# Causal linear attention with routed experts: scores in halves of 64 keys, two heads stacked on the partitions, the mask on diagonal blocks alone

**Profiler page.** How to read it: one execution, slowest core, us unless ns; L and a number is a source line. 1 busy time by engine, 2 the same in 40 slices (tenths; PEclk the granted TensorE clock), 3 DMA queues, 4 the chain that set the end, 5 groups by cost and what they waited for, 6 DMA issues and landing times.

```text
span 432.5 us, 9805 instructions
## 1 busy us (share of the span) xinstructions
PE 373.2 (86%) x3446; PEld 293.8 (68%) x3446; DVE 330.6 (76%) x878; ACT 206.0 (48%) x347; POOL 232.6 (54%) x295
## 2 busy tenths in 40 slices
PE   3696979999989989999999999996169999999980
PEld 0553657777767767677776777875059999788970
DVE  6573694999999999899998979989817676566730
ACT  1765243664564573572572572335226555344510
POOL 4333133293483583574475364372167888888664
PEclk9999899999999999999998998999569999999996
DMA  8201400703503513322420440538178888886444
GB/s 246 96 0 24 149 2 8 199 2 107 176 25 105 163 38 106 127 70 74 135 93 3 133 120 2 186 114 275 55 194 245 205 190 192 225 226 125 64 50 49
DMA packets 40869, 49.72 MB, mean 115 GB/s; under 512 B 6409, under 2 KB 33034, under 8 KB 40834
## 3 DMA queue, kind: packets, MB, share of 16 engines
q1 hardware_dynamic: 33666, 36.55, 26.8%
q0 software_dynamic: 7168, 12.72, 14.9%
HBM read 31.84 MB, written 17.42 MB: 114 GB/s over the span
## 4 chain that ended last, share of the span: by engine, by line
PE 43%; DVE 26%; issue 10%; POOL 7%; DMA 6%; ACT 5%; POOLq 1%; DVEq 0%; SPq 0%
DVE sT L1632 6%; PE quad L1117 6%; PE bank L1042 5%; PE bank L1147 5%; PE bank L1064 4%; DVE kcum L1598 4%; POOL out L701 4%; PE bank L1175 3%; DMA xg<-token_rows,tok_i 3%; POOL xg L690 2%; DVE stat L1577 2%; PE bank L1391 2%; PE quad L1042 2%; PE bank L1393 2%; PE bank L1392 2%
## 5 line engine op out<-in xcount | busy, mean ns | idle before, releaser
L1632 DVE TENSOR_TENSOR sT<-quad,causal 128x1024 f32<-128x1024 f32 x64 | 74.5, 1204 | 0.7 <-PE quad L1117 0.7
L701 POOL DMA_INDIRECT out<-x,tok_i x32 | 52.5, 1640 | 16.3 <-issue 8.2
L1117 PE MATMUL quad<-q_bd,kT 32*128 32x256 f32 x512 | 46.5, 408 | 12.1 <-DVE sT L1632 10.9
L690 POOL DMA_INDIRECT xg<-token_rows,tok_i x32 | 35.1, 1097 | 24.7 <-DVE tok_i L1920 13.3
L1117 PEld LDWEIGHTS quad<-q_bd,kT 32*128 32x128 f32 x512 | 27.1, 184 | 26.0 <-DVE sT L1632 18.8
L613 POOL TENSOR_TENSOR x<-x_sb,bo_g 128x256 f32<-128x256 f32 x32 | 22.3, 728 | 36.3 <-DVE in_slot L1769 21.8
L956 ACT ACTIVATE in_hi<-quad 128x512 fp32r<-128x512 f32 x32 | 19.1, 598 | 40.6 <-PE quad L1393 40.2
L1147 PE MATMUL bank<-sT,v_pad 128*32 128x128 f32 x1024 | 38.3, 291 | 0.0
L1391 PE MATMUL bank<-w_hi,in_hi 128*128 128x256 f32 x128 | 37.1, 290 | 0.3 <-DVE in_lo L1936 0.3
L1936 DVE SCALAR_TENSOR_TENSOR in_lo<-quad,in_hi 128x512 fp32r<-128x512 f32 x32 | 22.0, 691 | 18.7 <-ACT in_hi L956 18.7
L1393 PE MATMUL bank<-w_lo,in_hi 128*128 128x256 f32 x128 | 36.2, 283 | 0.0
(11 more groups left out here) (227 smaller groups left out, 969.4 us busy)
## 6 DMA issues: line engine op xcount, KB each, us to landing
x_sb<-x SPq DMA_DIRECT2D x8, 512.0 KB, 4.0
out<-x SPq DMA_DIRECT2D x8, 512.0 KB, 4.0
token_rows<-mod_all SPq DMA_DIRECT2D x8, 512.0 KB, 4.4
w_sb<-w1T SPq DMA_DIRECT2D x8, 512.0 KB, 5.0
w_sb<-w2T SPq DMA_DIRECT2D x8, 512.0 KB, 4.7
token_rows<-h SPq DMA_DIRECT2D x7, 528.0 KB, 3.1
rden<-rden_rows SPq DMA_DIRECT2D x56, 64.0 KB, 2.6
mod_all<-mod_rows SPq DMA_DIRECT2D x8, 384.0 KB, 4.9
```

The lines of the kernel that those rows point to most:

```text
L690: gp.indirect_dma_start(out=xg[q][:, t, :], out_offset=None, in_=rows, in_offset=bass.IndirectOffsetOnAxis(ap=tok_i[:, 0, at:at + 1], axis=0),
L701: gp.indirect_dma_start(out=out_rows, out_offset=bass.IndirectOffsetOnAxis(ap=tok_i[:, 1, at:at + 1], axis=0), in_=y_sb[q][:, t, :], in_of ...
L1117: last = mm(quad[:, r, k * 2 * P:(k + 1) * 2 * P].rearrange("p (s i) -> p s i", s=2), kT[b.p][at, k, tok(t)], q_bd[b.p][at, k, :, tok(t)], ...
L1632: v.tensor_tensor(sT[t % 2][:, 8 * a:8 * (a + 1), :].rearrange("p (r s) i -> p r (s i)", s=2), quad[:, 2 * a:2 * a + 2, :].rearrange("p r ...
```

**Timings so far.**

| | us |
|---|---|
| timed runs, median of 3 (lowest to highest) | 436.19 (436.03 to 438.6) |
| profiled execution, span from first to last instruction | 432.5 |
| TensorE matmul busy in the span | 373.2 (86%) |
| TensorE weight load busy | 293.8 (68%) |
| VectorE busy | 330.6 (76%) |
| ScalarE busy | 206.0 (48%) |
| GpSimd busy | 232.6 (54%) |
| mean granted TensorE clock | 0.955 |

**Computes.**

```python
# h = layernorm(x) * (1 + ca) + sa                    per batch
q = phi(h @ Wq.T + bq); k = phi(h @ Wk.T + bk); v = h @ Wv.T + bv      # phi = elu + 1
def step(carry, inp):                                 # one chunk of 128 tokens, one head
    S, z = carry
    qi, ki, vi = inp
    scores = jnp.einsum('bqd,bkd->bqk', qi, ki)
    scores = jnp.where(mask, scores, jnp.zeros((), scores.dtype))      # mask = tril(128 x 128)
    num = jnp.einsum('bqk,bkd->bqd', scores, vi) + jnp.einsum('bqd,bde->bqe', qi, S)
    kcum = jnp.cumsum(ki, axis=1) + z[:, None, :]
    den = jnp.sum(qi * kcum, axis=-1, keepdims=True)
    out = num / den
    return ((S + jnp.einsum('bkd,bke->bde', ki, vi), z + ki.sum(axis=1)), out)
x = x + ga * (out @ Wo.T + bo)
# then: h = layernorm(x) * (1 + cb) + sb; router, top 2 of 8 experts, capacity 512;
# relu(tokens @ W1.T) @ W2.T, weighted, added back at the tokens' rows
```

**Patch.**

- The scores of a tile are made in two halves `c` of 64 keys. The weights are `k_bd`, where the keys of two heads stand side by side, each with the other head's rows zero, so the output partitions hold 64 keys of one head and 64 of the other. Half 0 has 128 query columns, half 1 has 64: the block of keys 64..127 with queries 0..63 is not made.
- VectorE masks only the diagonal 64x64 blocks: 128x512 for each instruction, where it was 128x1024. ScalarE copies the block below the diagonal (`lower`), after VectorE has masked the same banks. The scores of the next tile and the numerator now wait for ScalarE.
- The numerator contracts over both heads of a pair at once with `v_bd`, with 128 or 64 columns. It needs `v` in that layout; ScalarE evicts `v` into `v_tok` in two instructions for each batch (four before), and four DMAs for each batch move it to `v_bd`.
- ScalarE spreads `k` where it spread `q`. The columns of `wvT` are permuted on the host, and the state update reads `v_tok` with a stride.

```diff
+        k_bd = [first(f"k_bd{p}", [P, KH, SUBS, 2, SUB]) for p in range(2)]
+        sT = [first(f"sT{r}", [P, GROUPS, KH, 3, SUB]) for r in range(2)]
+        v_tok = [first(f"v_tok{p}", [P, TILES, 2, P]) for p in range(2)]
+        v_bd = [first(f"v_bd{p}", [P, SUBS, 2, P]) for p in range(2)]
...
+        def quad_pairs(a):
+            return quad[:, 2 * a:2 * a + 2, :].rearrange("p r (k c i) -> p r k c i", k=KH, i=SUB)
...                                                       # SyncE
+            def v_by_heads(b):
+                if isinstance(b.n, int):
+                    wait(sp, S["zero_v"], 2)
+                sp.wait_ge(S["v_on"], 2 * (b.n + 1))
+                for half in range(2):
+                    for s in range(2):
+                        sp.dma_start(v_bd[b.p][s * SUB:(s + 1) * SUB, half:SUBS:2, s, :],
+                                     v_tok[b.p][half * SUB:(half + 1) * SUB, :, s, :]).then_inc(v_bd_on[b.p], 16)
...                                                       # step: after den_by_rows(front)
+                if front:
+                    v_by_heads(front)
...                                                       # ScalarE
+            def lower(b, t):
+                for a in range(2):
+                    act.wait_ge(S["masked"], 2 * (TILES * b.n + t) + a + 1)
+                    act.activation(sT[t % 2][:, 2 * a:2 * a + 2, :, 1, :], quad_pairs(a)[:, :, :, 1, :], ACT.Copy)\
+                        .then_inc(S["lower_on"], 1)
             def front_v(b, r):
                 act.wait_ge(S["v_mm"], 2 * b.n + V_ORDER.index(r) + 1)
-                for t in range(2):
-                    act.activation(v_pad[b.p][:, 2 * r + t, :, 0:4:3, :],
-                                   V_BANK[r][:, t * D:(t + 1) * D]
-                                   .rearrange("p (a b c) -> p a b c", b=2, c=HD), ACT.Copy)\
-                        .then_inc(S["v_on"], 1)
+                wait(act, v_bd_on[b.p], 16 * 4 * b.h)
+                act.activation(v_tok[b.p][:, 2 * r:2 * r + 2, :, :],
+                               V_BANK[r][:, :].rearrange("p (t s i) -> p t s i", t=2, s=2), ACT.Copy)\
+                    .then_inc(S["v_on"], 1)
...                                                       # ScalarE's step
                     high_h(front, 1)
+                if attend:
+                    lower(attend, 0)
+                if front:
                     act.wait_ge(S["h_mm"], KH * front.n + 2)
                     high_h(front, 0)
                     front_h(front, 0)
+                if attend:
+                    lower(attend, 1)
+                if front:
                     exp_q(front, 1)
...
                 if front:
-                    spread_q(front)
+                    spread_k(front)
                     front_kt(front, 0)
+                if attend:
+                    lower(attend, 2)
                 if route:
                     route_e(route)
+                if attend:
+                    lower(attend, 3)
...                                                       # TensorE, scores
                 for k in range(KH):
-                    for r in range(GROUPS):
-                        if k == 0 and r % 2 == 0:
-                            wait(pe, S["masked"], 2 * (TILES * b.n + t) - 1 + r // 2)
-                        at = slice(ROWS32 * r, ROWS32 * (r + 1))
-                        last = mm(quad[:, r, k * 2 * P:(k + 1) * 2 * P].rearrange("p (s i) -> p s i", s=2),
-                                  kT[b.p][at, k, tok(t)], q_bd[b.p][at, k, :, tok(t)], start=True, stop=True)
+                    for c in range(2):
+                        for r in range(GROUPS):
+                            if k == 0 and c == 0 and r % 2 == 0:
+                                wait(pe, S["lower_on"], 2 * (TILES * b.n + t) - 1 + r // 2)
+                            at = slice(ROWS32 * r, ROWS32 * (r + 1))
+                            to = slice((4 * k + 2 * c) * SUB, (4 * k + 2 * c + 2 - c) * SUB)
+                            last = mm(quad[:, r, to], k_bd[b.p][at, k, 2 * t + c, :, :],
+                                      qT[b.p][at, k, t * P + c * SUB:(t + 1) * P], start=True, stop=True)
...                                                       # TensorE, numerator
-                for h in range(HPH):
-                    head = k * HPH + h
-                    at = 32 * (h // 2)
-                    pair = v_pad[b.p][:, t, head // 2, :, :].rearrange("p a b -> p (a b)")
-                    last = mm(o_bank[at:at + 32, k * P:(k + 1) * P], pair[:, 32 * (h % 2):32 * (h % 2) + 32],
-                              sT[t % 2][:, 4 * (h // 2) + 2 * k + h % 2, :], start=(t == 0 and h % 2 == 0), stop=(h % 2 == 1),
-                              skip_group_check=True)
+                for c in range(2):
+                    for r in range(GROUPS):
+                        two_heads = v_bd[b.p][:, 2 * t + c, :, :].rearrange("p s i -> p (s i)")
+                        last = mm(o_bank[ROWS32 * r:ROWS32 * (r + 1), k * P + c * SUB:(k + 1) * P],
+                                  two_heads[:, k * GROUPS + r:2 * P:HPH],
+                                  sT[t % 2][:, r, k, 2 * c:2 + c, :].rearrange("p c i -> p (c i)"),
+                                  start=(t == 0 and c == 0), stop=(c == 1), skip_group_check=True)
...                                                       # TensorE, state update
+                by_head = v_tok[b.p][:, t, :, :].rearrange("p s (d k r) -> p k r s d", k=KH, d=HD)
...                                                       # VectorE
-                    v.tensor_tensor(sT[t % 2][:, 8 * a:8 * (a + 1), :].rearrange("p (r s) i -> p r (s i)", s=2),
-                                    quad[:, 2 * a:2 * a + 2, :].rearrange("p r (k c) -> p (r k) c", k=KH),
-                                    causal[:, :, :].rearrange("p s i -> p (s i)").unsqueeze(1)
-                                    .to_broadcast([P, 4, 2 * P]), ALU.mult).then_inc(S["masked"], 1)
+                    v.tensor_tensor(sT[t % 2][:, 2 * a:2 * a + 2, :, 0:3:2, :].rearrange("p r k c i -> p (r k) c i"),
+                                    quad_pairs(a)[:, :, :, 0:3:2, :].rearrange("p r k c i -> p (r k) c i"),
+                                    causal_sub[:, :].unsqueeze(1).unsqueeze(1)
+                                    .to_broadcast([P, 2 * KH, 2, SUB]), ALU.mult).then_inc(S["masked"], 1)
```

More of the change, by code:

```diff
@@ L35 @@
 ROWS32 = 32
+SUB = P // 2
+SUBS = SEQ // SUB
 GROUPS = P // ROWS32
@@ L121, in adaln_kernel @@
         head_sum = sb("head_sum", [P, KH, HEADS])
-        causal = sb("causal", [P, 2, P])
+        causal = sb("causal", [P, P])
+        causal_sub = sb("causal_sub", [P, SUB])
         odd_head = sb("odd_head", [P, 1])
@@ L205, in first @@
             return first_ctx.enter_context(nc.sbuf_tensor(name, shape, dt))
-        q_bd = [first(f"q_bd{p}", [P, KH, 2, SEQ]) for p in range(2)]
+        k_bd = [first(f"k_bd{p}", [P, KH, SUBS, 2, SUB]) for p in range(2)]
         kT = [first(f"kT{p}", [P, KH, SEQ]) for p in range(2)]
@@ L215, in adaln_kernel @@
         rden = [first(f"rden{p}", [P, KH, SEQ]) for p in range(2)]
-        sT = [first(f"sT{r}", [P, HEADS, P]) for r in range(2)]
-        v_pad = [first(f"v_pad{p}", [P, TILES, HEADS // 2, 4, HD]) for p in range(2)]
+        sT = [first(f"sT{r}", [P, GROUPS, KH, 3, SUB]) for r in range(2)]
+        v_tok = [first(f"v_tok{p}", [P, TILES, 2, P]) for p in range(2)]
+        v_bd = [first(f"v_bd{p}", [P, SUBS, 2, P]) for p in range(2)]
         qT = [first(f"qT{p}", [P, KH, SEQ]) for p in range(2)]
@@ L247, in adaln_kernel @@
         wmod_sb = [qT[0], qT[1], kT[1]]
-        flat = [sT[r][0:BATCH, :, :].rearrange("b h i -> b (h i)") for r in range(2)]
+        all_flat = [sT[r][:, :, :, :, :].rearrange("b r k c i -> b (r k c i)") for r in range(2)]
+        flat = [all_flat[r][0:BATCH, :] for r in range(2)]
         mod_sb = flat[0][:, 0:MODS * D].rearrange("b (m d) -> b m d", m=MODS)
@@ L253, in adaln_kernel @@
         mod_sign = flat[1][:, 2 * D:4 * D].rearrange("b (m d) -> b m d", m=2)
-        bv_wide = sT[1][:, HEADS - KH:HEADS, :]
+        bv_wide = all_flat[1][:, 4 * D:5 * D].rearrange("p (k i) -> p k i", k=KH)
         two = [ctx.enter_context(nc.psum_tensor(f"bank{i}", [P, 512], F32)) for i in range(2)]
@@ L337, in adaln_kernel @@
         gathered = [[sem(f"gathered{q}_{t}") for t in range(SLOT_TILES)] for q in range(2)]
+        v_bd_on = [sem(f"v_bd_on{p}") for p in range(2)]
         SMALL = 18
@@ L549, in _ @@
             gp.memset(ident[:, :], 0.0).then_inc(S["ident_on"], 1)
-            gp.memset(causal[:, :, :], 1.0).then_inc(S["mask_on"], 1)
+            gp.memset(causal[:, :], 1.0).then_inc(S["mask_on"], 1)
             gp.memset(same_head[:, :], 1.0).then_inc(S["mask_on"], 1)
@@ L557, in _ @@
             gp.wait_ge(S["mask_on"], 2)
-            gp.affine_select(out=causal[:, :, :], in_=causal[:, :, :], compare_op=ALU.is_ge, fill=0.0,
```

(75 more changed lines are left out.)

2 lines of the change are left out of this document (1 added, 1 removed).

**Effect.** Slower: a run takes 5.0% more time than it did.

The changed kernel takes 458.7 us (median of 4; 455.39 to 465.62) where the kernel before takes 436.11 us beside it: a ratio of 1.0495, with a 95% interval of 1.0434 to 1.0557. All ratios in this document leave out executions that took over 1.5% longer than the fastest of the same kernel, and so can differ a little from the quotient of the medians. The profiled execution of the changed kernel has a span of 453.7 us, 21.2 us more than before.

What follows compares the result with a forecast made beforehand. TensorE and VectorE limited attention together; VectorE would stop limiting and TensorE stay. About 1 us a batch, plus a little in the first batches and the tail, made -6 us: 430 us, range 421 to 444.

Steps and rivals of the forecast that it cites:

- VectorE's mask at 670 ns and 34 us given back: Attention masks on VectorE: 512 columns take about 670 ns each; all 64 give back 34 us, over 4 us a batch.
- ScalarE's 64 copies add 24 us and are absorbed by its idle time: ScalarE in attention: 64 copies of 256 columns at 380 ns add 24 us, absorbed by an engine with 45% idle time.
- the exception, an in-order stream that makes TensorE wait: ScalarE's copies are absorbed except where its in-order stream makes TensorE wait for one; no size was given.
- TensorE's scores cost what they did, with twice the records and 0.75 of the columns: Scores on TensorE: streaming falls to 0.75, but 32 loads of 54 ns take 1.7 us a tile, as now: no gain.
- The numerator loses 0.1 to 0.2 us a tile: Numerator on TensorE: 32 records of 35 ns a tile keep their count; some 0.1 to 0.2 us a tile may go.
- The copies of v have several us before the numerator needs them: DMAs of v: they have several us before the numerator on TensorE needs their data.
- The sum, at most 2 us a batch to win and half of it expected: TensorE's idle time in attention, 4.15 us in 70: at most 2 us a batch to win, half expected; -6 us in all.
- The rival that the prediction named, loads and matmuls of the short scores not overlapping, about 450 us: Scores on TensorE: a record pair costs 54 + 25 ns, 2.5 us a tile instead of 1.7; about 450 us; slower 0.22.

**Why the prediction was wrong.**

It forecast 430 us, and the kernel took 458.7, outside the range of 421 to 444.

The main cause, shown: ScalarE became a link between VectorE's mask and TensorE, and its in-order stream had the copy for tile 2 behind 2.7 us of work of another batch. In every batch of the steady stage TensorE stood still for 1.9 to 2.0 us in one piece, and in three of the five batches from 75 to 260 us its clock then fell to 1.2 GHz, for 3 to 7 us. With that copy moved ahead of the spreading of `k`, and nothing else changed, the ratio to the kernel before went from 1.0495 to 1.0134.

The second cause, shown: the four copies of `v` were issued ahead of the router's rows on SyncE, and the reciprocals of the denominators, 32 KB that VectorE needs, took 4.5 us to land instead of 1.5. With the copies issued behind the rows they landed in 2.1 us and the ratio was 1.0343; adding such copies to the kernel before cost it 1.5%. With both moves the kernel took 427.6 us where the one before takes 435.3, a ratio of 0.9804. The two moves gave 3.6 and 1.5 points alone and 6.9 together; the surplus of 1.8 is little more than the uncertainty of the four ratios, but it says that the two waits are hardly independent.

Step by step:

- *VectorE's mask at 670 ns and 34 us given back:* right. It took 668 ns, and the 64 masks went from 74.5 to 40.5 us. VectorE's busy time fell by 26.6 us in all; its running sum over `k` took 28.3 us where it had taken 24.2. VectorE stopped limiting.
- *ScalarE's 64 copies add 24 us and are absorbed by its idle time:* the cost was right (384 ns each, 23.2 us in all), and "absorbed" is the step that failed: in each steady batch TensorE stood still for 1.9 to 2.0 us until one of these copies was done. The share of idle time of an engine says nothing of where it is idle. The prediction named the exception, an in-order stream that makes TensorE wait, and then gave it no price. The price could be read before: in the kernel before, the timeline of ScalarE shows 2.18 us of spreading and 0.58 us of eviction from 125.06 to 127.72, while VectorE masks tile 2 from 125.5 to 127.8 and TensorE starts on each half as it comes.
- *TensorE's scores cost what they did, with twice the records and 0.75 of the columns:* right in the outcome and not in its sum. The prediction took 1.7 us a tile both for the scores as they were and for 32 loads of 54 ns; but its own row, 11.8 us over eight tiles, is 1.5 us, and the new loads came 33 ns apart. Where nothing holds them up, 16 records with 256 columns took 1.08 us before, start to start of the next group (148.81 to 149.89), and 32 records with 128 or 64 columns 1.05 us after (154.23 to 155.28).
- *The numerator loses 0.1 to 0.2 us a tile:* right, if at the upper end: 1.05 us before and 0.84 after (144.76 to 145.81, 155.28 to 156.12).
- *The state update was not in the sum:* it reads `v_tok` with a step of 32 bytes, and a group of four records went from 0.54 us to 1.02 (142.55 to 143.09, 153.21 to 154.23), 1.4 us in a batch. With contiguous reads it is back at 275 ns a record from 407. Yet with the two waits all but gone, making it contiguous changed the time by 3 us of 428 only, inside the measurement's uncertainty. The Trainium skill's "SBUF — State Buffer", section "Door 1: The DMA port swizzle", says that SBUF is read in lines of 16 bytes and a crossing to a new line at every access is penalised; a step of 32 bytes crosses at every fp32 value, and the state update's operand agrees. The numerator's weights, read with the same step, took 144 ns a load with both moves made and 110 ns when read contiguously as well, and their matmuls took 44 and 42 ns of TensorE's time a record.
- *The copies of v have several us before the numerator needs them:* true, and beside the point. The numerator did not wait for them. The prediction looked at their consumer and not at what stands behind them in the same queue: the rows, and behind those the way of the reciprocals, which ended about 1 us before VectorE needed them in the kernel before (the issue of the last DMA ended at 147.5, such a DMA landed some 2.6 us after its issue, and the multiplication by the reciprocals began at 150.97).
- *The sum, at most 2 us a batch to win and half of it expected:* with both waits all but removed a batch took 31.8 us in most of the steady stage instead of 33.3, and the kernel 7.7 us less. The gain was rightly sized, but not made up as forecast: from 75 to 245 us TensorE's idle time fell from 8.3 to 4.8 us, about 0.7 us a batch, and about as much came from less busy time a batch (an estimate from its busy shares, 161.7 and 165.2 us of 170, and the length of a batch), which the prediction had at almost nothing. The two waits, 22.6 us against 436 and 31 us against the kernel with both moves, were not in the sum.
- *The rival that the prediction named, loads and matmuls of the short scores not overlapping, about 450 us:* the side was right and the mechanism wrong. It needed 2.5 us a tile, and the scores take 1.05.

The clock. In the kernel before it fell once from 75 to 245 us, for 3.4 us. In the changed kernel the mean from 75 to 260 us is 0.94, which is 11 us of TensorE's full speed; with both moves it is 1.00 and does not fall from 75 to 245 us. In one such fall TensorE had been idle 1.97 us immediately before, and then took 1.22 us for a group that takes 0.60 us. The Trainium skill's "TensorE: Matmul & The Clock Gate", section "HAM oscillation — how this bites in real kernels", describes a like pattern, TensorE starting at the low clock again behind a wait in each turn of a loop. In this case's rows the wait is one on another engine. In the kernel without any copies of `v`, where a wait for ScalarE of 1.9 to 2.0 us stands in each of the five batches from 75 to 245 us, the clock fell once in each. But it does not fall behind every such wait: in the changed kernel it fell behind the waits for ScalarE that ended at 97.68, 136.36 and 173.89 us, and behind one of 2.44 us for the reciprocals that ended at 125.16, but not behind those of 1.97 us that ended at 211.88 and 246.42. Of the last five of the six steady batches, the two without a fall took 34.6 and 34.5 us and the three with one or two took 36.0, 40.0 and 37.9, where the kernel before takes 33.0 to 34.2; the waits for the reciprocals differ between them too. How much of the 22 us that the early copy gave is the wait and how much the clock was not separated by a run.

What stays open: why the running sum over `k` took longer in the changed kernel (28.3 us for 16, 24.2 before), and what the three parts outside the six steady batches owe to the same two waits: the start (1.9 us), the last two batches (3.1) and the experts (1.4). In the last two batches the trace has one more wait for each, 1.8 us for ScalarE's copy and 2.2 us for the reciprocals. The start does not look like an effect of either: with only ScalarE's copy moved, the first reciprocal came at 41.40 us, with both moves at 43.46, against 43.84 in the changed kernel and 41.88 before. Open too is what limits the kernel with both moves.

**What to carry to other kernels.**

When work moves from a full engine to one with idle time, place it in that engine's stream first and ask what stands ahead of it at the moment when its input is ready: here the first half of the input was ready at about 134.3 us and all of it at 134.9, the work began at 135.93 behind an unrelated 2.7 us, and moving one call took the ratio from 1.0495 to 1.0134. Do the same for a DMA queue: a new transfer that waits for a late producer holds up everything behind it, including transfers that were early on purpose. Look at the longest single wait of the busiest engine, not the total: five waits of 2.0 us, with half the clock behind three of them, cost far more than ten of 0.5 us. And where two waits stand in one loop, also measure with both removed: here the moves gave 3.6 and 1.5 points alone and 6.9 together.

**What the runs showed of the hardware.**

Two things were not expected. Twice as many fp32 matmuls on row groups, with 128 or 64 columns instead of 256, ran in the same time with their 128-column loads (32 in 1.05 us, 33 ns each). A single load takes 186 ns by its record, so several of them overlap. And an fp32 moving operand of 128 columns read with a step of 32 bytes took 407 ns a record, against 274 ns in pieces of 64 bytes (the kernel before) and 275 ns in one piece. In TensorE's time that is 271 against 152 ns.
